# Products with unread results in TensorE's gaps ahead of the pipelined part of an attention kernel

### Which function is being tuned?

```python
def attn(x, qkv_w, out_w):                     # x: (2, 1024, 128), layer-normalized
    q, k, v = split(einsum('btd,ed->bte', x, qkv_w), 3)   # to 16 heads of 64
    q = q * cos + rotate_half(q) * sin
    k = k * cos + rotate_half(k) * sin
    s = einsum('bhqd,bhkd->bhqk', q, k) * 64 ** -0.5
    s = where(causal, s, -inf)
    o = einsum('bhqk,bhkd->bhqd', softmax(s), v)
    return einsum('bte,de->btd', heads_merged(o), out_w)

x = x + attn(layernorm(x), qkv_w, out_w)
x = x + experts(layernorm(x), ...)             # top 2 of 8, an expert over capacity is dropped whole
```

### Which lines change?

A helper `unread` issues float32 products of the identity with the first 256 columns of `y` (the input rows); their results go to a PSUM bank and nothing reads them. Eight of them stand ahead of the first frame: four between the turning of the second token group and the projections that need it, four behind these projections. Fourteen are placed in the first frame: two behind `S02+`, two behind `S01+`, one behind `S00+`, four behind `XT3` and five behind `S13+`. The loop over the later steps is unchanged.

```diff
-PE_EXTRA = {"first": placed("S00+: XT2 XT3", "Q12: XD0"), "over": placed("Y1-: GT0 GT1 GL0 GT2 GL1")}
+PE_EXTRA = {"first": placed("S02+: UO2", "S01+: UO2", "S00+: UO1 XT2 XT3 UR4", "S13+: UR5", "Q12: XD0"), "over": placed("Y1-: GT0 GT1 GL0 GT2 GL1")}
...
+            def unread(count, out_bank):
+                for _ in range(count):
+                    nc.tensor.matmul(out_bank, ident[:, :], y[:, 0:2, :].rearrange("p t d -> p (t d)"), start=True,
+                                     stop=True)
+
...
+                elif item[0] == "UO":
+                    unread(item[2], o_ps[:, 0:256])
+                elif item[0] == "UR":
+                    unread(item[2], ring_ps[:, 1, 0:256])
...
             turn_xn(1, s_ps[:, 0, 512:1024], False)
+            pe.wait_ge(load_x[0], 16)
+            unread(4, o_ps[:, 0:256])
             pe.wait_ge(xn_split, 2)
             for x in sorted(range(2, 4), key=lambda x: J_RANK[x,]):
                 fill(x)
+            unread(4, o_ps[:, 0:256])
             pe.wait_ge(load_gate, 16)
             pe.wait_ge(const_ready, 2)
             run(pe, PE_ORDER, step, PE_EXTRA, PE_LAST, PE_OVER)
```

### What does the profiler show before the change?

How to read it: one execution, slowest core, us unless ns; L and a number is a source line. 1 busy time by engine, 2 the same in 40 slices (tenths; PEclk the granted TensorE clock), 3 DMA queues, 4 the chain that set the end, 5 groups by cost and what they waited for, 6 DMA issues and landing times.

```text
span 542.7 us, 12621 instructions
## 1 busy us (share of the span) xinstructions
PE 492.3 (91%) x4066; PEld 341.6 (63%) x4066; DVE 424.5 (78%) x1367; ACT 315.6 (58%) x736; POOL 252.2 (46%) x149
## 2 busy tenths in 40 slices
PE   1669899999999999999999999999999999987832
PEld 0326566767676776767766767677766766655732
DVE  5759496979787878879696979787878979695457
ACT  1355565848384856666575848495766666564210
POOL 2604645381809181645537280909173644500435
PEclk9768999999999999999999999999999999999955
DMA  6103526171716152443526170715253442606020
GB/s 186 78 0 121 114 93 137 72 165 42 181 49 166 32 163 64 146 91 107 120 87 150 43 184 39 183 40 153 50 160 77 123 105 92 138 1 145 2 79 0
DMA packets 25928, 53.97 MB, mean 99 GB/s; under 512 B 5936, under 2 KB 13360, under 8 KB 25904
## 3 DMA queue, kind: packets, MB, share of 16 engines
q1 hardware_dynamic: 25040, 52.45, 37.4%
q10 hardware_dynamic: 864, 1.22, 0.6%
HBM read 4.36 MB, written 1.05 MB: 10 GB/s over the span
## 4 chain that ended last, share of the span: by engine, by line
PE 84%; DVE 5%; POOL 5%; issue 3%; DMA 1%; ACT 1%; SPq 0%; POOLq 0%; DVEq 0%; ACTq 0%
PE s_ps L1007 25%; PE ring_ps L1020 14%; PE o_ps L1052 14%; PE o_ps L1034 10%; PE ring_ps L1068 6%; PE ring_ps L989 5%; PE ring_ps L980 3%; PE ring_ps L982 3%; PE ring_ps L981 3%; DVE y L818 1%; POOL qk_r L552 1%; POOL qk L542 1%; POOL qk_swap L542 1%; DMA y<-in_x 1%; DVE stats L705 1%
## 5 line engine op out<-in xcount | busy, mean ns | idle before, releaser
L790 DVE CUSTOM_DVE_ANT_0 p_head<-s_ps,mask 128x512 f32<-128x512 f32 (+7 forms) x256 | 186.5, 754 | 30.0 <-issue 29.9
L640 ACT ACTIVATE p_head<-p_head,neg_max 128x512 f32<-128x512 f32 (+7 forms) x256 | 195.3, 765 | 22.6 <-DVE neg_max L790 22.6
L542 POOL TENSOR_TENSOR qk<-qk,cos_s 128x1024 f32<-128x1024 f32 x30 | 71.1, 2372 | 218.6 <-DMA qk_swap<-qk 218.6
L1007 PE MATMUL s_ps<-qk_r 64*128 64x512 f32 (+3 forms) x768 | 159.1, 526 | 9.4 <-DVE neg_max L790 6.5
L1007 PEld LDWEIGHTS s_ps<-qk_r 64*128 64x128 f32 x768 | 66.9, 190 | 67.8 <-issue 58.7
L1020 PE MATMUL ring_ps<-ident,p_head 128*128 128x128 f32 x672 | 96.4, 281 | 4.7 <-DVE y L818 2.4
L1020 PEld LDWEIGHTS ring_ps<-ident,p_head 128*128 128x128 f32 x672 | 77.2, 143 | 26.4 <-issue 11.9
L652 ACT ACTIVATE o_t<-o_ps 128x512 f32<-128x512 f32 x32 | 19.1, 597 | 121.9 <-PE o_ps L1052 121.9
L818 DVE SCALAR_TENSOR_TENSOR y<-ring_ps,inv_sum,y 128x128 f32<-128x128 f32 x256 | 70.5, 343 | 18.9 <-PE ring_ps L1068 17.4
L798 DVE COPY pt<-ring_ps 128x512 f32<-128x512 f32 (+2 forms) x112 | 63.7, 602 | 20.6 <-PE ring_ps L1020 20.5
L1052 PE MATMUL o_ps<-pt,v 128*64 128x256 f32 (+3 forms) x640 | 79.5, 395 | 0.0
(11 more groups left out here) (92 smaller groups left out, 378.2 us busy)
## 6 DMA issues: line engine op xcount, KB each, us to landing
regrouped<-by_block SPq DMA_DIRECT2D x256, 120.0 KB, 2.3
qk_swap<-qk SPq DMA_DIRECT2D x64, 256.0 KB, 2.4
y<-in_x SPq DMA_DIRECT2D x4, 256.0 KB, 7.1
w_qk<-in_qkv_wT SPq DMA_DIRECT2D x8, 128.0 KB, 2.1
out_y<-y SPq DMA_DIRECT2D x1, 1024.0 KB, 5.1
cos_s<-in_cos ACTq DMA_DIRECT2D x1, 512.0 KB, 4.5
sin_s<-in_sin ACTq DMA_DIRECT2D x1, 512.0 KB, 5.7
w_v<-in_qkv_wT SPq DMA_DIRECT2D x8, 64.0 KB, 1.9
```

Of the source, the lines that this page charges most:

```text
L542: pool.tensor_tensor(dst[:, hf, :, :], dst[:, hf, :, :], rotary(tab, hf), ALU.mult).then_inc(rope_part, 1)
L640: nc.scalar.activation(rows, rows, ACT.Exp, scale=-1.0, bias=neg_max[:, n:n + 1], accum_out=row_sum[:, b % 2, c, h, j:j + 1]).then_inc(pro ...
L790: nc.vector.tensor_tensor_reduce(probs[c][h][:, p_off(c, j):p_off(c, j) + w], s_bank(c, j, h)[:, 0:w], mask[:, 8 * P - w:8 * P], -1.0, 3.4 ...
L1007: mm = nc.tensor.matmul(s_bank(c, j, h)[:, 512 * hf:512 * hf + width], qk_r[rows, b % 2, c, 0, j * P:(j + 1) * P], qk_r[rows, b % 2, hf, 1 ...
```

### How fast was the old version?

| | before |
|---|---|
| median of 3 runs | 544.12 us (541.43 to 544.43) |
| profiled execution, its own time | 544.48 us |
| its span | 542.7 us |
| TensorE matmul busy | 492.3 us (91%), 4066 records |
| VectorE busy | 424.5 us (78%) |
| ScalarE busy | 315.6 us (58%) |
| GpSimd busy | 252.2 us (46%) |
| mean granted TensorE clock | 0.955 of full speed |
| TensorE busy, 72 to 100 us | 27.97 of 28 us |
| TensorE busy, 200 to 300 us | 99.76 of 100 us |

### Did it help?

About level: a run takes 0.48% less time than it did.

| | before | after |
|---|---|---|
| median, 17 runs each | 544.06 us (541.28 to 545.35) | 541.22 us (539.54 to 541.32) |
| ratio of the times | | 0.9952, 95% interval 0.9937 to 0.9967 |
| profiled execution, its own time | 544.48 us | 541.24 us |
| its span | 542.7 us | 539.4 us |
| mean granted TensorE clock | 0.955 | 0.975 |

What follows compares the result with a forecast made beforehand. Before TensorE's unbroken stretch from about 64 us, a chain of waits through scores and VectorE's row maxima bounds the start; 1.0 + 0.7 + 2.2 + 1.8 = 5.7, some 0.7 more, less 1.2, about 5 us: 539.0 us, range 536.0 to 543.0.

Steps and rivals of the forecast that it cites:

- The clock is raised and the two wide score groups become short: At the start, filled gaps hold the higher clock; groups of 3.79 and 3.36 us take about 1.6 each, gaining 2.2 and 1.8.
- The start moves up by about 5 us: The dense TensorE part begins about 5 us earlier: 5.7 us on the chain, some 0.7 from projections, less 1.2 for overrun.
- The first scores: Two score groups in the first frame, 3.36 us together; at the higher clock the first is delivered about 1 us earlier.
- the short scores: Scores behind the first ones in the first frame; at the higher clock they come about 0.7 us earlier.
- The overrun of 1.2 us: Fill at the start running past its gap on TensorE, set against the gain as a cost of 1.2 us.
- Four fill products: Fill in the idle 1.7 and 2.6 us ahead of the wide groups: 0.5 us each, 2 for four, 2.5 for five.
- the stretch of the projections: Projections behind the wide score groups: some 0.7 us more gained, as ScalarE will not be ready much earlier.
- An earlier entry reaches the end nearly whole: From about 64 us TensorE is busy without a break, so the roughly 5 us gained before should nearly all remain.
- The way to the other side: Clock stays low during fill; nine products need 9 us where 4.3 were idle: about 549 us; slower by over 0.5%, chance 0.08.

Runs made afterwards that it cites:

- the first experiments: Four kernels: nine end products added to the change, 539.57 us; against the kernel before, those nine alone 543.53, only the eight 543.79, only the fourteen 541.17 us.

### Why was the prediction right in its direction and its range, and where it missed?

The main cause of the measured outcome: the fill keeps TensorE at the higher clock through the start, so that the dense part of the kernel begins at 56.85 us instead of 61.82 us; 1.7 of these 5.0 us are given back at the end, where a short stretch at the lower clock moved from transposes with slack to block products on the chain (5.16 us for 3.50). With nine unread products in the idle stretches at the end the same start gave 539.57 us, against 541.22 us for the change; with these nine alone, and no fill at the start, it was 543.53 us. So the start is worth 4.0 us when the end is held, and the end costs the change 1.65 us.

**539.0 us, between 536.0 and 543.0.** The measured 541.22 us lies inside, 2.2 us above the likeliest value. A gain of about 5 us was forecast, and 2.8 us were measured. The gain is 0.48% (0.33 to 0.63%), just short of the 0.5% to which a chance of 0.74 was given; the interval leaves both sides open.

**The clock is raised and the two wide score groups become short.** Right in kind, too large in size. The groups took 1.99 and 1.78 us for 3.79 and 3.36, where about 1.6 us each were forecast, and the granted clock from 36 to 40 us is 1.00 and was 0.50. The 1.6 us came from the row at 48.77 us of the trace before, which was read as the same shape and is not. VectorE takes its maxima over 768 columns there, over 1024 and 896 behind the wide groups. So the groups gave 1.8 and 1.6 us instead of 2.2 and 1.8. Both shorten as fill stands ahead of them: with only the eight products ahead of the frame they took 2.66 and 3.36 us, with only the fourteen in the frame 1.99 and 1.77 us. The page "TensorE: Matmul & The Clock Gate" of the Trainium skill, in its section "What's actually happening", says that the array's clock follows how busy the array has lately been. These runs agree: the second group took 3.36 us without fill ahead of it and 1.78 us with it.

**The start moves up by about 5 us.** The sum held, 61.82 - 56.85 = 4.97 us, but not its terms: that it held was partly luck, as errors in both directions cancelled. The first scores gave 1.0 us, as forecast, and the short scores 0.3 us instead of 0.7. The overrun of 1.2 us that was set against the gain did not come. Four fill products took 1.89 us and five 2.43, where 2 and 2.5 were forecast (from 0.27 us for a product of 128 columns, although four in 1.16 us make 0.29), and the five ended 0.23 us before the next scores began, which waited for VectorE. In place of the overrun stood a cost that the forecast did not have. VectorE's rotary multiplication, begun 1.3 us earlier, ran into GpSimd's normalization and took 2.01 us for 1.22, so that the first wide group began only 0.5 us earlier. The wide groups then gave 1.8 and 1.6 us, and the stretch of the projections 1.1 instead of 0.7, until ScalarE became what ends last. The first wide group's 0.5 us, 1.8, 1.6 and 1.1 add up to the 5.0 us.

The multiplication started inside the normalization, which ran to 27.53 us, and ended 1.1 us after it, near the 1.22 us that it takes alone. With the eight products ahead of the frame and nine at the end it started 0.2 us later against the normalization, and again ended 1.1 us after it. "SBUF — State Buffer" of the Trainium skill, section "SBUF: two separate sides", says that a VectorE operation with two SBUF inputs and a GpSimd operation that reads SBUF lock each other out, and the one that comes second waits for the whole of the first. The rows agree: 0.93 us of waiting and 1.08 us of work.

**An earlier entry reaches the end nearly whole.** This is the step that failed. It rested on TensorE being busy without a break from 64 us on, which is true in the kernel before only to 479.7 us. There short waits begin, and at 500.97 us stands one of 2.36 us. In the kernel after TensorE waits for VectorE twice near the end, for 2.36 and 2.04 us, and the clock falls behind that. The fall came between 500 and 502 us in the trace before and close to 502 us in the trace after, while the work there had moved up by 5.0 us. So another piece of work met it: the 30 block products, on the chain, took 5.16 us for 3.50. The rest of the kernel behind the start went from 480.9 to 482.6 us by it, and to 480.7 us with the end filled. Where the fall lands isn't fixed: with only the eight products ahead of the frame it came earlier, between 498 and 500 us, met the transposes (3.85 us) and cost nothing, the rest being 480.9 us.

**The way to the other side.** That the clock stays low while the fill runs, at 549 us, didn't happen with the whole change. Without the eight products ahead of the frame it was seen in small: the first two fill products took 2.07 us in one execution and 1.39 us in another, against 1.13 us, and in the first of them the second step's wide scores began 2.4 us earlier instead of 5.0.

### What carries over to other kernels?

Where an engine on the chain alternates between short bursts and short waits, compare the length of one row at both clock levels before counting its work: here the same products took 3.36 us and 1.77 us. Raising the clock once ahead of such a stretch was not enough here: with the gaps of 2.03 and 2.58 us in it left open, the groups behind them took 2.66 and 3.36 us. Size the fill of a gap so that the engine that TensorE waits for still comes last. Fill that begins at the lower clock overruns: here two products took 2.07 us for 1.13 and held up the scores behind them. And work that is moved up in time meets the later clock changes elsewhere: look at every stretch up to the end in which the engine waits, not only at the stretch that is changed.

### What was not expected of the hardware?

The spread between executions seems to come from the clock as well, as fill takes it away. The kernel before ranged from 541.21 to 545.97 us over 31 runs beside the first experiments; with fill at both ends ten runs lay between 539.39 and 539.79 us. The change alone had two levels, thirteen runs from 541.04 to 541.32 us and four from 539.54 to 539.72 us. The lower level is that of the kernel with the end filled, so in these four the lower clock at the end may have cost nothing, but none of them was traced. With one and the same unfilled start, the second step's wide scores began at 61.82 us in the kernel before and at 60.70 us with fill at the end alone. "TensorE: Matmul & The Clock Gate" of the Trainium skill, section "What's actually happening", says that the moment at which the clock changes isn't tied to the start of a kernel; these two starts agree.

The recorded clock could not be trusted at the beginning of a trace here. With the fourteen products alone the windows show 1.00 from 12 to 48 us throughout, while the first scores took 3.35 us and two fill products 2.07 us, the lengths of the lower clock; with the whole change the same rows took 1.77 and 1.13 us. A window of that run:

```profile
20.00:24.00 4.00, 3.31 (x8) 1.59 (x9) 3.34 (x3) 1.19 (x2) 3.69 (x5) 1.00 0.16 65
```

The lengths of equal rows are the better witness here. "TensorE: Matmul & The Clock Gate" of the Trainium skill warns in its section "Seeing it yourself" against trusting single clock events of a trace.
